# A two-layer attention and expert kernel: similarity norms and first keys beside the projections, one key projection with DMA copies, probabilities turned by TensorE

### What does this kernel compute?

```python
# layer 0: tokens are split in two classes by a similarity, and attend within their class
q_n = q_pure / jnp.linalg.norm(q_pure, axis=-1, keepdims=True)
qg_n = q_g / jnp.linalg.norm(q_g, axis=-1, keepdims=True)
sim = (qg_n[None, None] * q_n).sum(-1).mean(-1)
sim = (sim - sim.min()) / (sim.max() - sim.min())
pos = sim > 0.9
...
# layer 1: 16 heads; keys and values come from one 16-wide latent, 32 more key channels are rotated
ckv = x @ Wkva
kv_latent, k_rope = (ckv[:, :, :R], ckv[:, :, R:])
kv = (kv_latent @ Wkvb).reshape(b, t, H, NOPE).transpose(0, 2, 1, 3)
q = jnp.concatenate([q_nope, _rope(q_rope)], axis=-1)
k = jnp.concatenate([kv, _rope(k_rope)], axis=-1)
v = jnp.concatenate([kv, jnp.zeros_like(k_rope)], axis=-1)
att = jnp.einsum('bhqd,bhkd->bhqk', q, k) / jnp.sqrt(jnp.float32(D))
att = jnp.where(mask, att, jnp.float32(-jnp.inf))
att = jax.nn.softmax(att, axis=-1)
y = jnp.einsum('bhqk,bhkd->bhqd', att, v)
x = x + y @ Wo   # then an RMS norm and a mixture of eight experts
```

### What does the change do?

In the projections stage the norms' roots, reciprocals, products and sums over the heads are computed per block, and the first two blocks' `k_x` are filled by DMA there. The class matmul is in bf16, and the class tables are computed by ScalarE (two), VectorE (one) and GpSimd (one). In layer 1, channels of the rotated part are reordered (even ones, then odd ones); one matmul gives keys, crossed keys and latents, VectorE rotates 32 rows, and twelve DMAs a block copy them to the other partitions. Probabilities are turned by TensorE through `t_ps` and copied by ScalarE; weighing uses a block-diagonal `lat_bd` of 64 columns; the output projection writes the two projection banks, in halves. `w_o` has 512 columns instead of 256. Residual sums of seven blocks move from the norm's stage into the loop, on GpSimd. The diff, cut to its core:

```diff
+        w_kx = sb(top, "w_kx", [P, 2 * ROPE + 4 * R])
+        w_o = sb(top, "w_o", [P, 4, C])
         own_b = sb(top, "own_b", [P, S], BF16)
...
-                for j in range(2):
-                    for m in range(4):
+                for m in range(4):
+                    for quad in range(4):
                         for a in range(2):
-                            h = 8 * j + 4 * a + m
-                            ins_ = pe.matmul(m_ps[32 * m:32 * m + 32, j * C:(j + 1) * C], wkvb_t[:, h, :], wo[:, h, :],
+                            h = 8 * (quad % 2) + 4 * a + m
+                            ins_ = pe.matmul(m_ps[32 * quad:32 * quad + 32, m * C:(m + 1) * C], wkvb_t[:, h, :], wo[:, h, :],
                                              start=(a == 0), stop=(a == 1))
...
+        def spread_keys(sp, blk, heads=range(H0)):
+            for h in heads:
+                row8 = slice(D0 * h, D0 * h + D0)
+                sp.dma_start(k_x[row8, blk % 2, :, h % (2 * HPG), :],
+                             k_f[row8, blk * BLK:(blk + 1) * BLK].rearrange("p (s k) -> p s k", k=S)).then_inc(d_kx[blk % 2], 16)
...
                     sp.dma_start(x_st[:, half], x_groups[:, bass.ds(blk * GPB, GPB), :]).then_inc(c_x[half], 16)
+                    if blk == 3:
+                        sp.wait_ge(d_zero, 1)
+                        sp.wait_ge(c_kfc, 1)
+                        spread_keys(sp, 0, range(0, 5))
+                    if blk == 4:
+                        spread_keys(sp, 0, range(5, 11))
+                    if blk == 5:
+                        spread_keys(sp, 0, range(11, H0))
+                    if blk == 6:
+                        sp.wait_ge(c_kfc, 2)
+                        spread_keys(sp, 1, range(0, 8))
+                    if blk == 7:
+                        spread_keys(sp, 1, range(8, H0))
 
             @block.tensor
...
+                def root(blk):
+                    norms = lie[:, 1, groups_in(blk), :]
+                    act.wait_ge(c_red, 2 * blk + 2)
+                    act.activation(norms, norms, ACT.Sqrt).then_inc(c_root, 1)
...
+                def cosines(blk):
+                    dots, norms = lie[:, 0, groups_in(blk), :], lie[:, 1, groups_in(blk), :]
+                    v.wait_ge(c_root, blk + 1)
+                    v.reciprocal(norms, norms).then_inc(c_inv, 1)
+                    v.wait_ge(c_inv, blk + 1)
+                    v.tensor_tensor(dots, dots, norms, ALU.mult).then_inc(c_cos, 1)
+                    v.wait_ge(c_cos, blk + 1)
+                    v.tensor_reduce(alike[:, groups_in(blk)], dots, AX_X, ALU.add)
 
                 v.tensor_tensor(qg[:, 0, :], g_row[:], g_row[:], ALU.mult).then_inc(c_g2, 1)
...
+            class_seq = sb(ph, "class_seq", [P, P], BF16)
             own_class = sb(ph, "own_class", W)
...
-            def _(sp):
-                for blk in range(2):
-                    spread_keys(sp, blk)
+            @block.gpsimd
+            def _(eng):
+                s = 3
+                pool.wait_ge(n_class, 1)
+                pool.tensor_scalar(class_q[:, :, S * s:S * (s + 1)], own_class[:], c("class_not")[:, s:s + 1],
...
+                act.activation(class_seq[:], c("class_seq"), ACT.Copy).then_inc(n_seq, 1)
                 act.wait_ge(n_class, 1)
-                for s in range(SEQ):
+                for s in range(2):
                     act.activation(class_q[:, :, S * s:S * (s + 1)], own_class[:], ACT.Identity, bias=c("class_own")[:, s:s + 1],
                                    scale=c("class_not")[:, s:s + 1])
 
...
-                    ins_ = pe.matmul(key_ps[:, n * BLK:(n + 1) * BLK], c("class_seq"),
+                    ins_ = pe.matmul(key_ps[:, n * BLK:(n + 1) * BLK], class_seq[:],
                                      spread[:, n * 16:(n + 1) * 16, :], start=True, stop=True)
...
-                v.wait_ge(n_root, 1)
-                done(v.reciprocal(inv[:], norm[:]))
-                done(v.tensor_tensor(inv[:], inv[:], lie[:, 0], ALU.mult))
-                done(v.tensor_reduce(sim[:, 0, :], inv[:], AX_X, ALU.add))
-                done(v.tensor_scalar(sim[:, 0, :], sim[:, 0, :], 1.0 / H0, None, ALU.mult))
...
+                                ALU.mult, ALU.add)
                 v.tensor_tensor(class_k[:], own_class[:], over_g(c("far_key")), ALU.mult)
...
+            def _(sp):
+                for blk in range(NBLK):
+                    half = blk % 2
+                    lat, turned, crossed = k_l[:, half, :], k_r[:, half, 0, :], k_r[:, half, 1, :]
+                    after(sp, f_lt, blk - 1)
+                    sp.wait_ge(f_kl, blk + 1)
+                    sp.dma_start(lat[0:HALF, :], lat[HALF:P, :]).then_inc(f_keys[half], 16)
+                    sp.wait_ge(f_kr, blk + 1)
+                    after(sp, f_scored, SPB2 * (blk - 1))
+                    for m in range(4):
+                        at = ROPE * m
+                        if m:
+                            sp.dma_start(turned[at:at + ROPE, :], turned[0:ROPE, :]).then_inc(f_keys[half], 16)
+                        sp.dma_start(crossed[at:at + R, :], turned[R:ROPE, :]).then_inc(f_keys[half], 16)
+                        sp.dma_start(crossed[at + R:at + ROPE, :], turned[0:R, :]).then_inc(f_keys[half], 16)
...
-                        pe.matmul(bank(K4)[:], wk[:], tokens(blk), start=True, stop=True).then_inc(f_k4, 1)
+                        pe.matmul(bank(KX)[:], w_kx[:], tokens(blk), start=True, stop=True).then_inc(f_kx, 1)
                         after(pe, f_ql, 4 * blk)
                         rope(blk, 0, ROPE0)
                     if part == 1:
+                        pe.wait_ge(f_turn, 2 * blk + 1)
+                        after(pe, f_added, 2 * (blk - 3) + 1)
+                        rope(blk, 1, ROPE1)
                         pe.wait_ge(f_kt, blk + 1)
-                        pe.wait_ge(f_turn, 2 * blk + 1)
-                        for m in range(2):
-                            rows64 = slice(64 * m, 64 * m + 64)
-                            pe.matmul(bank(SEL0 + m)[:], c("spread")[rows64, :], k_tmp[rows64, :],
-                                      start=True, stop=True).then_inc(f_sel, 1)
-                        pe.wait_ge(f_kr, 2 * blk + 1)
-                        pe.matmul(bank(KL)[:], w_kl[:], tokens(blk), start=True, stop=True).then_inc(f_klm, 1)
+                        pe.wait_ge(f_kl, blk + 1)
+                        after(pe, f_added, 2 * (blk - 3) + 2)
+                        rope(blk, 2, ROPE2)
                     if part == 2:
-                        pe.wait_ge(f_kr, 2 * blk + 2)
-                        rope(blk, 1, ROPE1)
-                        pe.wait_ge(f_kl, blk + 1)
...
                     after(pe, f_turned, n)
...
+                def turn_back(n, gg):
+                    pe.wait_ge(f_scaled, n + 1)
+                    after(pe, f_moved, PAIR * n + gg)
+                    chunks = rows[:, n % 3, :].rearrange("p (m g c) -> p m g c", m=4, g=PAIR)
+                    for m in range(4):
+                        ins_ = pe.transpose(t_ps[:, m * P:(m + 1) * P], chunks[:, m, gg, :], ident)
+                    ins_.then_inc(f_back, 1)
...
                     if n % SPB2 == 0:
-                        pe.wait_ge(f_lv, n // SPB2 + 1)
-                    pe.wait_ge(f_back, n + 1)
...
+                    pe.wait_ge(f_moved, PAIR * (n + 1))
                     after(pe, f_kept, n)
                     for gg in range(PAIR):
-                        g = n % SPB2 * PAIR + gg
                         for s in range(SEQ):
-                            for a in range(2):
-                                for m in range(4):
-                                    heads = prob[:, n % 2, m, gg].rearrange("p (j a) q -> p j a q", a=2)[:, :, a, :]
-                                    ins_ = pe.matmul(o_ps[32 * m:32 * m + 32, gg * SEQ + s],
-                                                     lat_v[:, n // SPB2 % 3, g, s, 2 * a:2 * a + 2], heads,
-                                                     start=(a == 0), stop=(a == 1))
+                            seq = (n % SPB2 * PAIR + gg) * SEQ + s
+                            at = (gg * 2 + s // 2) * P
+                            ins_ = pe.matmul(o_ps[64 * (s % 2):64 * (s % 2) + 64, at:at + P], lat_bd[:, blk % 2, seq],
+                                             p_t[:, n % 2, gg, :, s, :], start=True, stop=True)
...
                 def project_out(blk):
+                    if blk + 3 < NBLK:
+                        pe.wait_ge(f_turn, 2 * blk + 7)
+                        pe.wait_ge(f_kt, blk + 4)
+                        pe.wait_ge(f_kl, blk + 4)
+                    else:
+                        pe.wait_ge(f_ql, 4 * NBLK)
+                        after(pe, f_added, 2 * blk)
                     pe.wait_ge(f_kept, SPB2 * blk + SPB2)
-                    after(pe, f_added, blk)
-                    for j in range(2):
```

(147 more changed lines are left out.)

84 lines of the change are left out of this document (42 added, 42 removed).

### What did one profiled run look like?

The page is one execution under the profiler, slowest core; times in us unless marked ns, Lnnn a source line. Parts: engine busy times, 40 slices in busy tenths (PEclk is TensorE's granted clock), DMA queues, the critical chain, the costliest instruction groups (busy, mean ns, idle before and its releaser), DMA issues. The chain is left out here.

```text
span 652.3 us, 21199 instructions
## 1 busy us (share of the span) xinstructions
PE 506.2 (78%) x9067; PEld 290.8 (45%) x9067; DVE 411.3 (63%) x659; ACT 249.8 (38%) x447; POOL 187.8 (29%) x184
## 2 busy tenths in 40 slices
PE   4677952678998579677988878878576629999996
PEld 2175631345655467433545545545441223444442
DVE  4364783498999357636655656655526576777765
ACT  2434422366777354245343434434123411222221
POOL 2007000153453234136645635636333000000000
PEclk9957995798999757899999999999885959999999
DMA  5702101011110012000000000000000000001001
GB/s 177 171 2 81 49 6 22 12 24 26 25 26 8 5 55 57 15 3 2 4 4 3 5 4 3 5 4 4 4 2 0 0 2 0 16 18 33 17 16 34
DMA packets 41454, 15.37 MB, mean 24 GB/s; under 512 B 22001, under 2 KB 41090, under 8 KB 41362
## 3 DMA queue, kind: packets, MB, share of 16 engines
q1 hardware_dynamic: 40114, 12.51, 8.5%
q10 hardware_dynamic: 1248, 1.51, 0.7%
HBM read 7.79 MB, written 2.10 MB: 15 GB/s over the span
## 5 line engine op out<-in xcount | busy, mean ns | idle before, releaser
L1286 POOL TENSOR_TENSOR f_rows<-f_rows,f_stat 128x1024 f32<-128x1024 f32 x32 | 61.2, 1913 | 70.5 <-DVE f_stat L1338 36.2
L862 POOL TENSOR_TENSOR d_rows<-d_rows,d_stat 128x1024 f32<-128x1024 f32 (+1 forms) x24 | 39.0, 1624 | 56.6 <-DVE d_stat L922 56.5
L1638 ACT ACTIVATE tanh<-g_ps 128x512 f32<-128x512 f32 x36 | 21.5, 597 | 77.6 <-PE g_ps L1600 68.2
L1213 PE MATMUL f_o_ps<-f_prob,lat_v 128*32 128x64 f32 x2048 | 35.9, 227 | 8.5 <-issue 7.6
L1213 PEld LDWEIGHTS f_o_ps<-f_prob,lat_v 128*32 128x32 f32 x2048 | 32.1, 115 | 20.8 <-issue 20.8
L1343 DVE STREAM_TRANSPOSE f_rows<-f_s_ps 128x1024 f32<-128x1024 f32 x16 | 20.0, 1250 | 33.6 <-PE f_s_ps L1198 33.6
L1651 DVE SCALAR_TENSOR_TENSOR gated<-tanh,g_ps 128x512 f32<-128x512 f32 x36 | 24.7, 687 | 25.3 <-ACT tanh L1638 25.3
L1136 PE MATMUL q_ps<-yn_f,wq_rope 128*128 128x512 f32 x64 | 33.3, 620 | 1.3 <-ACT k_l L1259 1.3
L928 DVE TENSOR_REDUCE d_stat<-d_s_ps 128x32 f32<-128x1024 f32 (+1 forms) x24 | 25.0, 1042 | 14.8 <-PE d_s_ps L792 14.8
L1600 PE MATMUL g_ps<-yn_f,wg 128*128 128x512 f32 x64 | 33.2, 600 | 1.3 <-PEq L1454 1.3
L1622 PE MATMUL dn_ps<-hidden,wd 128*128 128x512 f32 x64 | 33.2, 600 | 1.1 <-DVE hidden L1664 1.1
(11 more groups left out here) (270 smaller groups left out, 1154.6 us busy)
## 6 DMA issues: line engine op xcount, KB each, us to landing
k_f<-in_x_dram SPq DMA_DIRECT2D x8, 256.0 KB, 3.1
x_st<-in_x_dram SPq DMA_DIRECT2D x8, 256.0 KB, 2.8
k_x<-k_f SPq DMA_DIRECT2D x128, 16.0 KB
out_dram<-total_t SPq DMA_DIRECT2D x8, 256.0 KB, 2.3
w_st<-w_subj_t SPq DMA_DIRECT2D x31, 64.0 KB, 1.8
con<-shape_constants_dram ACTq DMA_DIRECT2D x1, 797.0 KB, 7.3
wq<-in_L_ffn_Wq_dram ACTq DMA_DIRECT2D x1, 512.0 KB, 6.0
w_subj<-in_L_cond_weight_dram SPq DMA_DIRECT2D x1, 512.0 KB, 4.7
```

Of the source, the lines that this page charges most:

```text
L862: pool.tensor_tensor(by_key(n), by_key(n), per_head(n, 2), ALU.mult).then_inc(d_scaled, 1)
L1213: ins_ = pe.matmul(o_ps[32 * m:32 * m + 32, gg * SEQ + s], lat_v[:, n // SPB2 % 3, g, s, 2 * a:2 * a + 2], heads, start=(a == 0), stop=(a ...
L1286: return pool.tensor_tensor(r, r, stat[:, n % 3, which, :].unsqueeze(2).to_broadcast([P, PAIR * H1, S]), op)
```

### How fast was the old version?

| what | value |
|---|---|
| time, median of 3 runs | 650.91 us (650.67 to 651.81) |
| the profiled execution, its time and its span | 654.04 us, 652.3 us |
| busy over the span: TensorE, VectorE, ScalarE, GpSimd | 78%, 63%, 38%, 29% |
| instructions of TensorE (matmuls) | 9067 |
| layer 1 loop, 276 to 482 us: TensorE, VectorE, ScalarE, GpSimd busy | 168.32, 116.52, 77.73, 101.06 us |
| granted TensorE clock in that stretch, of full speed | 0.98 |

### Faster or slower?

The edit saved 5.8% of the run time.

The changed kernel takes 613.89 us (612.03 to 615.16), against 651.36 us before: a ratio of 0.9422, 95% interval 0.9395 to 0.945, or 37.5 us less. The prediction was 627 us, 612 to 643.

A forecast was written before the change was run, and what follows sets the result against it. The prediction took TensorE to limit the layer 1 loop and key-transfer issue to hold the similarity stage; 10 + 19 - 5 = 24 us gained, giving 627 us, range 612 to 643.

The forecast's parts named there:

- TensorE as the limit of the loop: Layer 1 loop: TensorE was taken to set the pace, busy 21.72 of 24.40 us.
- Two selecting matmuls and a latent projection, 2.9 us a block: Layer 1 keys: removing these matmuls saves about 2.9 us per block, evictions waited for included.
- The period falls to about 21 us, so 19 us: Layer 1 loop: the period falls from 23.4 to about 21 us, 8 times 2.4, gaining 19 us.
- the turns of probabilities: Layer 1 loop: 16 added transposes on TensorE, 1.09 us per eight, cost 2.2 us.
- the shared banks: Layer 1 output projection shares two projection banks; a later query projection waits for VectorE's sums, about 1.5 us.
- part of the unexplained stalls: Layer 1 loop: fewer instructions should also end some unexplained stalls; no size was given.
- The first block's twelve key transfers cost 4 us once: Layer 1: the first block's twelve key transfers add 4 us, one time only.
- The residual sums were off the path: Layer 1 residual sums, moved by the change: taken as off the path, with no gain counted.
- The similarity stage: Should end near 104 instead of 116 us; less 2 us lost in the projections, a gain of 10 us.
- The doubled output weights: The output projection's doubled weights were to cost 1 us.

### Why was the prediction right in direction and too small?

**Main cause of the outcome.** The kernel went from 651.36 to 613.89 us mainly because TensorE, which limits the layer 1 loop, is busy for less time there and waits less. From the first to the last turn of scores the loop fell from 174.8 to 145.3 us, 29.5 of the 40.5 us between the two profiles; TensorE's busy time fell by 15.3 us, its idle time by 14.2. The larger part is the single key projection: with the keys made as before, and all else changed, the kernel took 643.55 us and the loop 170.9 us; with the keys changed and the weighing as before, 618.34 us and 155.5 us. So the keys are worth 19 to 26 us of the loop (174.8 less 155.5, and 170.9 less 145.3; the latter is about 22 when a stretch at clock 0.80 is taken off), the weighing 4 to 10 us (174.8 less 170.9, and 155.5 less 145.3). Over the whole of layer 1 attention, 212.6 us before and 184.5 after, the new weighing is worth less: with the new keys and the old weighing it took 193.1 us, so 8.6 us, and with the old keys and the new weighing 215.9 us, 3.3 more than before. About 7 us of that last time are the clock's (3 in the loop, 4 ahead of it, where 234 matmuls took 18.5 us at 0.73 instead of 14.3 at 1.00), so about 4 us are left; the clock differed by run at both ends of the loop, and these figures are estimates. The second cause is the 32 key transfers moved out of the similarity stage: with them put back there the stage took 26.0 instead of 11.9 us and the kernel 631.68 us.

**TensorE as the limit of the loop: right.** VectorE given 15 us more work in the loop lengthened it by 0.7 us (615.89 us in all); TensorE busy for 11.5 us more lengthened it by 10.9 us (628.10 us). The rival, that the gain came from probability transposes leaving VectorE, is ruled out.

**"Two selecting matmuls and a latent projection, 2.9 us a block": right.** Over the 7.5 blocks between the first and the last turn that is 22 us; with the keys as before the loop was longer by 22 us, the clock's share taken off.

**"The period falls to about 21 us, so 19 us": the step that was too small.** The period of a block was to fall from 23.4 to 21 us; it fell from 23.3 to 19.4. The terms named for it (2.9 us for the keys, 1.0 for the weighing, less 2.2 for the turns of probabilities, less 1.5 for the shared banks) add up to 0.2 us a block, not 2.4; the rest had been laid on "part of the unexplained stalls" without a figure. What the runs show per block: keys 2.6 to 2.9; weighing, turns and output projection together 0.2 (1.3 us of busy time in the loop; the weighing took 1.09 us a step, not 1.5); shared banks minus 0.4, not minus 1.5 (3.1 us in 15 steps); and 1.6 us of stalls, idle time of TensorE without a releaser (24.5 to 12.1 us in the loop). These come from different runs and add up to 4.0 to 4.3 us, against 3.9 measured. With the old weighing the stalls were 24.4 us again, though TensorE's busy time differed by only 1.3 us. The weighing thus pays through the stalls and hardly through its passes.

**"The first block's twelve key transfers cost 4 us once": wrong.** They did hold VectorE up by 2.8 us there, but the separate key projections and their evictions left the same stretch: from the first key projection to the first turn of scores took 17.2 us at a clock of 0.90, before 18.6 at 1.00. The way from the last turn to the norm, which the prediction does not mention, grew from 19.2 to 22.0 us; with the weighing as before it was 17.0, with the keys as before 23.3, so this goes with the weighing and not with the transfers.

**"The residual sums were off the path": wrong.** GpSimd's 9.25 us of sums had held up four products on VectorE beside them, 5.18 us instead of 0.88, at the head of the norm's chain. With the sums put back there the stage took 53.9 us instead of 50.2, and the kernel 617.31 us. Two of the products then took 2.43 and 2.37 us and each ended 0.1 us after one of the sums; the two behind the last sum took 0.27 us each. The Trainium skill, "SBUF — State Buffer", section "Who interferes with whom", says that of a VectorE instruction in a two-port mode, which tensor_scalar can enter, and a GpSimd instruction the one that comes first blocks the other fully for its whole length; the trace agrees, though it does not show in which mode the products ran.

**The similarity stage: right in sum.** 10 us were forecast for it and the projections together; 9.4 came: 13.5 off the stage, where about 12 were forecast, and 4.1 on the projections, where 2 were. Of the 4.1, 1.3 go with the transfers (41.8 us with them put back, 43.1 without); that the rest is the norms' work was not tested. The doubled output weights were put at 1 us; the stages up to the projections grew by 1.7.

That 613.89 us still lies in the range is owed to the range's width: all larger errors (loop, first transfers, residual sums) went the same way, and the lower bound was 612.

### What carries over to other kernels?

Find the engine that fills a loop, then price every matmul, wait and stall on that engine alone, and check that the terms add up to the forecast: 15 us of work on VectorE moved this loop by 0.7 us. Idle time without a releaser on an engine with thousands of small instructions is a term of its own; here fewer, wider instructions gained 12 us through it while the busy time changed by 1.3. What a loop gains, its beginning and end can take back in part, so read the whole stage too. Before calling work on GpSimd free, look at what VectorE runs at that moment: here the hold-up showed as longer instructions (2.4 us instead of 0.27), not as idle time.

### What did the runs show of the hardware that was not expected?

TensorE's idle time without a releaser goes with the loading of its instructions. The page of each kernel lists the transfers of queue q8, kind "instruction", as count, MB and share; before, after and with the old weighing:

```profile
q8 instruction: 72, 1.18, 0.8%
```

```profile
q8 instruction: 59, 0.97, 0.6%
```

```profile
q8 instruction: 71, 1.16, 0.8%
```

The loop's stalls were 24.5, 12.1 and 24.4 us; with the old keys 60 transfers and 13.0 us. Each transfer moves 16,384 bytes, and their number follows TensorE's matmuls and weight loads: with the old weighing there are 3072 more of these than in the changed kernel and 12 more transfers, with the weighing done twice 512 more and 2 more, so 256 to a transfer. The Trainium skill, "Advanced Engine Details and Errata", section "ISA Cache", gives lines of 16 KB, 256 instructions each; the sizes agree. The times of the transfers in the traces tie the stalls to them: in the loops of all eight kernels there are 100 such stalls, and every one ended 1.2 to 1.6 us after the end of a q8 transfer, although such moments make up only about a tenth of the loop. So the stalls come with the loading. What decides whether a transfer is followed by one is open: 18 of 39 were in the loop before, 9 of 28 after, 20 of 39 with the old weighing, and 9 of 30 with the weighing done twice, where the stalls did not grow. The number of instructions alone does not set the time, then, and no run changed the loading alone.

With the transfers put back into the similarity stage, each of the 32 cost the queue about 0.77 us of issue (24.52 us together). The stage, whose other work was over after 10.7 us, lasted until the last issue and in all 26.0 us.
